# Kernel with a WKV scan, a shared MLP and routed experts: the first two elements in a written order, a second numerator buffer, clearing in five parts

**Profile.** One profiled execution on the slowest core, in us unless ns is written; L12 is line 12 of the kernel. 1 busy time (PEld: TensorE's weight loads), 2 busy tenths in 40 slices (PEclk: granted clock), 3 DMA queues, 4 the chain that ended last, 5 costly groups with the idle time before them and its releaser, 6 DMA issues.

```text
span 1229.3 us, 26044 instructions
## 1 busy us (share of the span) xinstructions
PE 1153.9 (94%) x8284; PEld 805.0 (65%) x8284; DVE 705.1 (57%) x1385; ACT 489.3 (40%) x901; POOL 632.7 (51%) x754
## 2 busy tenths in 40 slices
PE   1487999999999999999999989999999999999998
PEld 1375777777777777777777767566666666666653
DVE  5776887787787787787887866222232222222112
ACT  5664453353353343443444344233333333333220
POOL 7886557357457456456457543344444444444320
PEclk9987999999999999999999989999999999999999
DMA  8465334333343333343443323989999999998739
GB/s 233 105 173 140 86 67 93 90 72 91 84 88 75 80 86 81 74 91 80 102 100 71 61 64 65 213 170 180 171 170 174 175 171 165 180 163 135 127 52 318
DMA packets 295942, 150.98 MB, mean 123 GB/s; under 512 B 236061, under 2 KB 260661, under 8 KB 295712
## 3 DMA queue, kind: packets, MB, share of 16 engines
q1 hardware_dynamic: 276960, 112.24, 40.3%
q0 software_dynamic: 18048, 37.47, 17.4%
q10 hardware_dynamic: 832, 0.02, 0.0%
HBM read 77.17 MB, written 52.31 MB: 105 GB/s over the span
## 4 chain that ended last, share of the span: by engine, by line
PE 82%; DVE 6%; issue 3%; DMA 2%; ACT 1%; POOL 1%; SPq 1%; DVEq 0%; POOLq 0%; ACTq 0%
PE PU L1074 30%; PE PU L1182 16%; PE PD L1107 13%; PE PD L1203 11%; PE PL L1182 5%; PE PR L1193 2%; DMA xT<-wkv 1%; PE PR L1217 1%; PE PT L1217 1%; PE PD L1217 1%; DVE wkv L1332 1%; PE PT L998 1%; DVE wkv L1349 1%; DVE srng L1367 1%; DMA k_d<-wkv 0%
## 5 line engine op out<-in xcount | busy, mean ns | idle before, releaser
L1074 PE MATMUL PU<-xT,wreg 128*128 128x256 f16 x4224 | 506.2, 276 | 3.5 <-DVE srng L1367 1.7
L1074 PEld LDWEIGHTS PU<-xT,wreg 128*128 128x128 f16 x4224 | 415.5, 99 | 85.2 <-issue 4.6
L803 POOL DMA_INDIRECT moe_d<-wkv,acc x71 | 112.1, 1578 | 216.8 <-ACT wkv L978 214.4
L1182 PE MATMUL PU<-acc,wkv 128*128 x1284 | 214.5, 312 | 0.0
L1107 PE MATMUL PD<-wreg,hreg 128*128 128x512 f16 x858 | 206.5, 379 | 0.3 <-issue 0.3
L1182 PEld LDWEIGHTS PU<-acc,wkv 128*128 128x128 f16 x1284 | 125.2, 98 | 69.3
L1604 DVE TENSOR_TENSOR wkv<-PR,wkv 128x384 f16<-128x384 f32 x71 | 39.6, 558 | 208.0 <-ACT wkv L972 154.5
L884 ACT ACTIVATE srng<-PU 128x256 f32<-128x256 f32 x176 | 66.9, 380 | 216.5 <-PE PU L1074 188.7
L1203 PE MATMUL PD<-acc,wkv 128*128 (+1 forms) x639 | 149.6, 379 | 1.5 <-DVE wkv L1604 1.5
L684 POOL TENSOR_TENSOR hreg<-srng,hreg 128x256 f16<-128x256 f32 x165 | 119.4, 728 | 43.2 <-ACT hreg L900 42.3
L1107 PEld LDWEIGHTS PD<-wreg,hreg 128*128 128x128 f16 x858 | 83.8, 98 | 74.1 <-issue 0.9
(11 more groups left out here) (178 smaller groups left out, 1340.4 us busy)
## 6 DMA issues: line engine op xcount, KB each, us to landing
wreg<-in_L_ffn_w_up_gate SPq DMA_DIRECT2D x48, 176.0 KB
acc<-in_x SPq DMA_DIRECT2D x32, 256.0 KB, 3.3
xhl_d<-wkv SPq DMA_DIRECT2D x32, 256.0 KB, 2.4
wkv<-in_ctx SPq DMA_DIRECT2D x112, 64.0 KB, 2.5
k_d<-wkv SPq DMA_DIRECT2D x28, 256.0 KB
wkv<-k_d SPq DMA_DIRECT2D x112, 64.0 KB
moe_d<-acc SPq DMA_DIRECT2D x13, 512.0 KB
out<-moe_d SPq DMA_DIRECT2D x2, 3328.0 KB, 21.0
```

Of the source, the lines that this page charges most:

```text
L803: pool.indirect_dma_start(out=moe_d, out_offset=bass.IndirectOffsetOnAxis(ap=didx[:, t:t + 1], axis=0), in_=ostage[t % 3], in_offset=None, ...
L1074: mm = pe.matmul(PU[r][:, gu * UN:(gu + 1) * UN], sU[:, m, gu, a, kt, :], xT[:, u.par, b, kt, :], start=(kt == 0 and a + b == 0), stop=(kt ...
L1182: mm = pe.matmul(up_set[t % 2][gu][:, 0:I], xgT[:, t % 4, a, kt, :], weights(h, ((gu * 2 + b) * KT + kt) * I, P, I), start=(kt == 0 and a ...
```

**Timings so far.**

- median of 3 runs: 1225.95 us (1223.76 to 1226.49)
- profiled execution: 1231.09 us, span 1229.3 us
- TensorE busy: 1153.9 us (94%)
- VectorE, ScalarE, GpSimd busy: 705.1, 489.3, 632.7 us
- mean granted TensorE clock: 0.988

**Task.**

```python
def wkv(time_decay, time_first, k, v):       # k = layernorm(x), v = ctx
    # aa, bb decay by exp(-exp(time_decay)) each step and take in exp(k)*v and exp(k)
    # y_t = (aa + exp(u + k_t) * v_t) / (bb + exp(u + k_t))
x = x + tanh(g_xattn) * wkv(decay, first, layernorm(x), ctx)
xn = layernorm(x)                             # 4096 tokens x 512
shared = (silu(xn @ Wg) * (xn @ Wu)) @ Wd     # 512 -> 2 x 1408 -> 512
routed = top-2 of 8 experts, 512 -> 2 x 352 -> 512, at most 1280 tokens for each expert
out = x + tanh(g_ffn) * (shared + routed)
```

**Modification.** The steps of units -2 and -1 are replaced on GpSimd, ScalarE, TensorE and VectorE by a function `prologue` that writes their order out; the sync engine, which issues the loads, keeps its steps. Tiles 0 and 2 get a numerator and denominator buffer of their own in a part of the hidden buffer that is free until step 7 of element 0; tile 1 no longer waits for tile 0's buffer. The low part of the first up weight is made by VectorE and not by GpSimd, with a semaphore of its own. The tables of the weights' splits and of the down weights' loads change. The one clearing DMA of 2560 KB in step 7 of element 0 becomes five of 512 KB in steps 1, 4, 5, 6 and 9 of element 1.

```diff
--- before.py
+++ after.py
@@ -94,16 +94,15 @@
 }
-UP_HI_AT = {(-2, 5): [0], (-2, 7): [1], (-2, 8): [2], (-2, 10): [3], (-1, 1): [4], (-1, 4): [5], (-1, 5): [6],
-            (-1, 6): [7], (-1, 9): [8], (-1, 10): [9], (0, 1): [10]}
-UP_LO_AT = {(-2, 7): [0], (-2, 9): [1], (-1, 2): [2], (-1, 4): [3], (-1, 5): [4], (-1, 9): [5], (-1, 10): [6],
-            (0, 0): [7], (0, 2): [8], (0, 4): [9], (0, 5): [10]}
-DN_HI_AT = {(0, 5): [0], (0, 6): [1], (0, 7): [2], (0, 9): [3], (0, 10): [4, 5], (1, 0): [6], (1, 1): [7],
-            (1, 3): [8], (1, 5): [9], (1, 6): [10]}
-DN_LO_AT = {(0, 7): [0], (0, 8): [1], (0, 9): [2], (0, 10): [3], (1, 0): [4, 5], (1, 2): [6, 7], (1, 4): [8],
-            (1, 5): [9], (1, 7): [10]}
+UP_HI_AT = {(0, 0): [7], (0, 1): [8], (0, 2): [9], (0, 3): [10]}
+UP_LO_AT = {(0, 0): [6], (0, 1): [7], (0, 2): [8], (0, 4): [9], (0, 5): [10]}
+DN_HI_AT = {(0, 7): [0], (0, 8): [1], (0, 9): [2], (0, 10): [3], (1, 0): [4], (1, 1): [5], (1, 2): [6], (1, 3): [7],
+            (1, 4): [8], (1, 5): [9], (1, 6): [10]}
+DN_LO_AT = {(0, 8): [0], (0, 10): [1], (1, 0): [2], (1, 1): [3], (1, 2): [4], (1, 3): [5], (1, 4): [6], (1, 5): [7],
+            (1, 6): [8], (1, 7): [9], (1, 8): [10]}
 W_LOAD_AT = {(-2, 6): [4, 5], (-2, 9): [6, 7], (-1, 1): [8], (-1, 2): [9, 10]}
-D_LOAD_AT = {(0, 3): range(0, 4), (0, 4): range(4, 8), (0, 5): range(8, JT)}
+D_LOAD_AT = {(-1, 9): range(0, 4), (0, 0): range(4, 8), (0, 1): range(8, JT)}
+ZERO_AT = {(1, 1): 0, (1, 4): 1, (1, 5): 2, (1, 6): 3, (1, 9): 4}
 
@@ -222,6 +221,7 @@
         nd = carve(2 * D).rearrange("p (n k t) -> p n k t", n=2, k=KT)
+        nd_first = hreg[:, HW - 4 * D:HW].bitcast(F32).rearrange("p (n k t) -> p n k t", n=2, k=KT)
         decay = carve(KT * SEG).rearrange("p (k s) -> p k s", k=KT)
@@ -357,7 +357,7 @@
         wd_in = [sem(f"wd_in{r}") for r in range(JT)]
-        wu_sc = sem("wu_sc"); wu_hi = sem("wu_hi"); wu_lo = sem("wu_lo")
+        wu_sc = sem("wu_sc"); wu_hi = sem("wu_hi"); wu_lo = sem("wu_lo"); wu_lo0 = sem("wu_lo0")
         wd_sc = sem("wd_sc"); wd_hi = sem("wd_hi"); wd_lo = sem("wd_lo")
@@ -400,14 +400,22 @@
 
+        def nd_of(c):
+            return nd_first if isinstance(c, int) and c in (0, 2) else nd
+
+        def before(c):
+
+            return (None, None, 1, 2)[c] if isinstance(c, int) and c < 4 else c
+
         block = es.enter_context(nc.Block())
...
         dn_v = s_dn.rearrange("(j p) c -> p j c", p=P)
-        MOE_PARTS = FIRST_HELD + 1
-        EARLY_PARTS = 11
+        MOE_PARTS = FIRST_HELD + len(ZERO_AT)
+        EARLY_PARTS = 10 + len(ZERO_AT)
+        assert (HTILES + 4) * P == len(ZERO_AT) * UN
         up_set = [(PU[0], PU[1]), (PU[2], PL)]
@@ -474,6 +482,12 @@
                              acc[:, bass.ds(u.v * UT * D, UT * D)].rearrange("p (j d) -> p j d", j=UT)).then_inc(moe_started, 16)
+
+            def clear_rows(n):
+                lo = NTOK - HTILES * P + n * UN
+                sp.wait_ge(pmade, PMADE)
+                sp.dma_start(moe_d[lo:lo + UN, :].rearrange("(p a) (b c) -> p (a b) c", p=P, c=P),
+                             zeros[:, :].unsqueeze(1).to_broadcast([P, UT * KT, P])).then_inc(moe_started, 16)
 
@@ -510,16 +524,15 @@
                                 sp.wait_ge(wd_lo, 5 if u.v == 1 and k == 0 else 6 if u.v == 1 else JT)
-                                sp.wait_ge(wu_lo, JT)
+                                sp.wait_ge(wu_lo0, 1)
+                                sp.wait_ge(wu_lo, JT - 1)
                             load_x(v.shift(2), k)
...
                         load_d(j)
-                    if key(u, s) == (0, 7):
-                        sp.wait_ge(pmade, PMADE)
-                        sp.dma_start(moe_d[NTOK - HTILES * P:NTOK + 4 * P, :].rearrange("(p a) (b c) -> p (a b) c", p=P, c=P),
-                                     zeros[:, :].unsqueeze(1).to_broadcast([P, (HTILES + 4) * KT, P])).then_inc(moe_started, 16)
+                    if key(u, s) in ZERO_AT:
+                        clear_rows(ZERO_AT[key(u, s)])
 
@@ -644,21 +657,21 @@
                                    ALU.mult)
-                if not first:
-                    pool.wait_ge(y_done, c)
-                pool.tensor_tensor(nd[:, 1], ekv, e12[:, 1, :].unsqueeze(2).to_broadcast([P, KT, P]),
+                if before(c) is not None:
+                    pool.wait_ge(y_done, before(c))
+                pool.tensor_tensor(nd_of(c)[:, 1], ekv, e12[:, 1, :].unsqueeze(2).to_broadcast([P, KT, P]),
                                    ALU.mult).then_inc(k2_ready, 1)
...
                 pool.wait_ge(scanned_d, c + 1)
-                pool.tensor_tensor(nd[:, 1], nd[:, 1], scan_out[:, 1, :, 0:P], ALU.add).then_inc(summed_d, 1)
+                pool.tensor_tensor(nd_of(c)[:, 1], nd_of(c)[:, 1], scan_out[:, 1, :, 0:P], ALU.add).then_inc(summed_d, 1)
 
...
                 pool.wait_ge(scanned, c + 1)
-                pool.tensor_tensor(nd[:, 0], nd[:, 0], scan_out[:, 0, :, 0:P], ALU.add).then_inc(summed, 1)
+                pool.tensor_tensor(nd_of(c)[:, 0], nd_of(c)[:, 0], scan_out[:, 0, :, 0:P], ALU.add).then_inc(summed, 1)
 
@@ -756,8 +769,31 @@
 
-            unit(Unit(0, -2), 1)
-            for v in range(-1, 2):
+            def prologue():
+                inv_std(0, 0)
+                factors(0)
+                inv_std(0, 1)
+                add_den(0)
+                factors(1)
+                add_num(0)
+                inv_std(0, 2)
+                split_up_lo(1)
+                add_den(1)
+                add_num(1)
+                inv_std(1, 0)
+                factors(2)
+                split_up_lo(2)
+                inv_std(1, 1)
+                inv_std(0, 3)
+                add_den(2)
+                add_num(2)
+                inv_std(0, 4)
+                split_up_lo(3)
+                split_up_lo(4)
+                split_up_lo(5)
+
+            prologue()
+            for v in range(2):
                 unit(Unit(0, v))
@@ -890,12 +926,14 @@
                     elif u.fixed and u.v == 1:
-                        act.wait_ge(wu_lo, JT)
+                        act.wait_ge(wu_lo, JT - 1)
                     elif buf < 2:
...
                         act.wait_ge(moe_started, 16 * MOE_PARTS)
+                if u.fixed and u.v == 0 and m == (HW - 4 * D) // (2 * UN):
+                    act.wait_ge(y_turned, 3)
                 act.wait_ge(h_ready, n + 1)
...
@@ -943,8 +979,29 @@
 
-            unit(Unit(0, -2), 1)
-            for v in range(-1, 2):
+            def prologue():
+                norm_k(0)
+                exp_k(0)
+                gate_factors()
+                norm_k(1)
+                split_up_hi(0)
+                exp_k(1)
+                split_up_hi(1)
+                norm_k(2)
+                split_up_hi(2)
+                split_up_hi(3)
+                split_up_hi(4)
+                exp_k(2)
+                norm_x2(Unit(0, 0), 0)
+                split_up_hi(5)
+                norm_x2(Unit(0, 0), 1)
+                norm_k(3)
+                exp_k(3)
+                split_up_hi(6)
+                norm_k(4)
+
+            prologue()
+            for v in range(2):
                 unit(Unit(0, v))
@@ -1023,7 +1080,7 @@
                     pe.wait_ge(ek_ready, c + 2)
-                turn(PT, nd[:, 0].rearrange("p k t -> p (k t)")).then_inc(y_turned, 1)
+                turn(PT, nd_of(c)[:, 0].rearrange("p k t -> p (k t)")).then_inc(y_turned, 1)
 
@@ -1059,7 +1116,7 @@
                 if u.fixed and u.v == 0:
-                    pe.wait_ge(wu_lo, m + 1)
+                    pe.wait_ge(*((wu_lo, m) if m else (wu_lo0, 1)))
                 free = ring_of(u, m)
...
@@ -1150,8 +1203,21 @@
             pe.transpose(PR[:, 0:2 * KT], tab_rows, ident[0:2 * KT, 0:2 * KT]).then_inc(tab_turned, 1)
-            unit(Unit(0, -2), 1)
-            for v in range(-1, 2):
+            def prologue():
+                first, second = Unit(0, 0), Unit(0, 1)
+                for k in range(UT):
+                    turn_k(first, k)
+                    turn_v(first, k)
+                turn_y(first, 0)
+                turn_k(second, 0)
+                turn_v(second, 0)
+                turn_y(first, 1)
+                logits(first, 0)
+                turn_k(second, 1)
+                logits(first, 1)
+
+            prologue()
+            for v in range(2):
                 unit(Unit(0, v))
@@ -1292,16 +1358,16 @@
                     dve.memset(scan_in[:, :, :, 0], 0.0).then_inc(carried, 1)
-                    dve.memset(nd[:, 1, :, 0], 1.0).then_inc(nd_ready, 1)
+                    dve.memset(nd_of(c)[:, 1, :, 0], 1.0).then_inc(nd_ready, 1)
                 else:
...
                 dve.wait_ge(nd_ready, c + 1)
-                if not (u.fixed and u.v == 0 and k == 0):
-                    dve.wait_ge(y_turned, c)
-                dve.tensor_tensor(nd[:, 0], v, nd[:, 1], ALU.mult).then_inc(d_used, 1)
+                if before(c) is not None:
```

(48 more changed lines are left out.)

**After the run.** Change in run time: -0.53%.

The changed kernel takes 1218.83 us (median of 6 runs, 1217.98 to 1219.78) against 1225.55 us before (6 runs). The ratio is 0.9947 with a 95% interval of 0.9934 to 0.996: faster by 6.7 us, half a percent, and not by the 17 us forecast. 1218.83 lies just inside the upper end of the forecast range, 1219, but the change that was measured is less than half of the one forecast.

The account below looks back on a forecast made before the run. TensorE was taken as the bound once it has its first full element. Terms of 8 + 4 + 5 = 17 us, perhaps 2 more for the clock and 2 off for side work, gave 1209 us, 17 less, range 1201 to 1219.

Parts of the forecast that it names:

- The clearing: Ahead of tile 3's logits: moving the 2.5 MB clearing behind element 0, cut in five, removes about 8 us.
- The early loads: Sync engine's issue queue: down weights' loads leaving from between two tiles' transposes brings the late transpose forward by up to 4 us.
- The sooner start: Prologue: written order and second numerator buffer let tile 1 scan while tile 0 is divided; element 0 starts 5 us sooner.
- The side work: Elements 0 and 1: side work pressed into less time makes some steps wait for weights' low parts; 2 us taken off.
- The clock: TensorE's granted clock, 0.84 in the stretch with the gap and 1.00 later: perhaps 2 us gained.
- A reading that was off: TensorE in the kernel before: 94% busy, with nearly all of its idle time before 102 us.

**Why the prediction was wrong.**

**The main cause.** The kernel is 6.7 us faster because the transposing DMA of tile 3 no longer stands right behind a clearing of 2560 KB. Before, the clearing was issued at 88.88 us and the transpose at 89.63; the transpose took 8.85 us to issue, TensorE idled 10.23 us, and the logits came at 101.42. After, it takes 1.26 us and they come at 92.18. Cutting and moving the clearing alone, in the old order and with the old loads, gave 1218.56 us, as much as the whole change (1218.83), against 1225.8 before.

The Trainium skill bears on this: "DMA: Bandwidth & Descriptors", section "Queues, rings and completion order", has each DMA engine consume the descriptors of one ring in their order. The traces fit this, though they show the time to issue and not the descriptors: the same transpose took 8.85 us to issue when it came 0.75 us behind the clearing, 3.79 when 6.0 us behind, and 1.26 with none ahead.

**The clearing, forecast at 8 us: right.** The step was that the clearing, issued just ahead of the transpose, holds it and TensorE back, and that moving it away gives 8 us. It is the one step that held: by itself it gave 7.3 us. The whole change has the logits 9.2 us sooner, and 6.7 remain at the end, since TensorE then waits for VectorE in element 1 (1.84, 1.77 and 0.73 us), which it did not before. With the clearing kept in one piece and only moved from step 7 of element 0 to step 4 of element 1 the kernel took 1220.4 us, so most of the term is the place and not the cut.

**The early loads, forecast at 4 us more: wrong.** The step was that the down weights' loads hold the late transpose back. But before, VectorE's split of tile 3 ended at 88.1 us and the transpose was issued at 89.6, so the queue could give 1.5 us at most. Nor was there a gap left to earn it in: 8 and 4 us are 12, and TensorE idled 10.23. With the clearing in five parts alone it idled 0.82 us ahead of the same logits, and with the loads early too not at all. That kernel took 1219.4 us, no less than the 1218.6 with the five parts alone. What they do is another thing: they bring the clearing's own issue forward. With the order and the loads of the change and the single clearing left in its old step, the clearing was issued at 83.05 us and not 88.88, and the kernel took 1219.5 us. So the two terms, 8 and 4 us, were added though they remove the same wait; together they are worth no more than the first alone, because below that wait lie VectorE's split, which ends near 88 us, and the end of TensorE's own work of element 0, near 91.5.

**The sooner start, forecast at 5 us: wrong twice.** It came out as 1.3 us (51.36 to 50.10), and even that does not reach the end. Its size, as the rows show it, with no run for each part: the written order lets tile 1 start its scans before tile 0 is summed, but puts the sum and the split of tile 0 behind them (tile 0's logits go from 35.20 to 42.08 us), gives VectorE the first weight's low part (2.03 us) ahead of the first division, and has the scans of tile 2 ahead of the split of tile 1. Its worth: element 0 is 11 steps of 2.78 us, 30.6 us, in a stretch of 42 us, so its start is not what bounds it. The logits of tile 2 came at 73.59 before and at 74.50 after, in spite of the sooner start. Two runs show this. With two more weights' low parts made in GpSimd's idle time element 0 started 2.0 us later, and the kernel took 1216.8 us, not slower. With tile 1's split put ahead of tile 2's scans it started at the same 50.0 us, tiles 2 and 3 were 3.2 us later, and the kernel took 1222.7 us, 3.9 us slower. The end follows the chain through tiles 2 and 3, and not the start; but it does not follow the logits of tile 3 alone. In the kernel with the single clearing left in its old step these came 3.6 us later than in the whole change, with tile 2 at its place, and 0.7 us of it were left in the medians.

**The side work, taken off at 2 us: near in size, wrong in its path.** The step was that some steps of elements 0 and 1 would wait for low parts of weights. The trace of the changed kernel shows no wait of TensorE for one. But the side work costs something: the start of element 0 is 1.3 us sooner than before, the logits of tile 2 are 0.9 us later (74.50 against 73.59), so 2.2 us are lost between the two. GpSimd's rows of the changed kernel in the first half of element 0:

```profile
50.27 6.77 POOL L687 TENSOR_TENSOR wreg<-acc,wreg 128x1024 f16<-128x1024 f32 x3
...
58.43 2.13 POOL L687 TENSOR_TENSOR wreg<-acc,wreg 128x1024 f16<-128x1024 f32 x1
60.51 1.04 POOL L658 TENSOR_TENSOR wkv<-wkv,e 128x512 f32<-128x512 f32 x1
...
62.64 0.22 POOL L642 TENSOR_SCALAR ve<-mv 128x1 f32<-128x1 f32 x1
...
64.67 2.12 POOL L687 TENSOR_TENSOR wreg<-acc,wreg 128x1024 f16<-128x1024 f32 x1
```

It stands nearly without a gap. Only 3 of the 11 weights' low parts are made before element 0 starts, one of them by VectorE, where it was 5; the other 8 (L687) are in element 0. The second normalisation of tile 2 (from 62.64) stands behind four of them, and its transpose can only follow. With two of them made sooner that normalisation started 1.6 us sooner on ScalarE, and the logits came 1.15 us sooner for tile 2 and 0.4 for tile 3. So GpSimd is one part of this chain. But it does not explain the 2.2 us: in spite of it the normalisation of tile 2 starts sooner in the changed kernel (64.83) than before (66.05). The loss comes right behind it, on ScalarE and VectorE. The kernel before, ScalarE and then VectorE:

```profile
66.05 0.81 ACT L863 ACTIVATE wkv<-acc,nmr,rstd 128x512 f32<-128x512 f32 x1 [3.33 <-POOL nmr L633]
...
67.78 0.36 ACT L884 ACTIVATE srng<-PU 128x256 f32<-128x256 f32 x1
```

```profile
68.52 1.82 DVE L1349 TENSOR_TENSOR wkv<-wkv 128x512 f16<-128x512 f32 x1
```

And the changed kernel, ScalarE and then VectorE:

```profile
64.83 0.81 ACT L899 ACTIVATE wkv<-acc,nmr,rstd 128x512 f32<-128x512 f32 x1 [6.09 <-POOL nmr L646]
...
66.26 1.04 ACT L876 ACTIVATE hreg<-hreg 128x1024 f32<-128x1024 f32 x1
67.33 1.06 ACT L878 ACTIVATE wreg<-hreg 128x1024 f16<-128x1024 f32 x1
...
68.60 0.36 ACT L920 ACTIVATE srng<-PU 128x256 f32<-128x256 f32 x1
```

```profile
68.99 0.42 DVE L1437 SCALAR_TENSOR_TENSOR srng<-PU,srng 128x256 f32<-128x256 f32 x1 [4.35 <-ACT srng L920]
69.34 1.86 DVE L1415 TENSOR_TENSOR wkv<-wkv 128x512 f16<-128x512 f32 x1
```

The change moved a weight's high part (L876 and L878, 2.1 us) in between the normalisation of tile 2 and the MLP step (L920). VectorE waits 4.35 us for that step, and its split of tile 2 (L1415) stands behind it in its order. So the split starts at 69.34, where it was 68.52 before, though the normalisation was 1.2 us sooner. This is read from the rows; no run took that high part away.

**The clock, forecast at 2 us: nothing came of it at the late logits.** Before, the granted clock was 0.54 from 101.6 to 108.0 us, near the lower of its two levels (1.2 of 2.4 GHz), behind the idle time of 10.23 us; in the whole change and with the clearing alone in five parts it was 1.00 in the same stretch of work. With the clearing alone, the 33 matmuls behind these logits took 3.90 us in place of 6.59, but the next turn then waited 2.48 us for VectorE. From the logits to that turn it was 6.59 us, against 6.66 before: TensorE waits for VectorE there, and the faster matmuls only lengthen that wait.

**A reading that was off.** The forecast took nearly all of TensorE's idle time in the kernel before to lie before 102 us. By its busy time in stretches it is 55.7 of 75.4 us, three quarters. The largest part of the rest lies from 600 to 800 us, and the change leaves it as it was (TensorE busy 188.1 us there before and 188.0 after).

**What to carry to other kernels.**

Don't add the gains of parts that remove the same wait: find, for the instruction that is released late, the next wait below the one removed (here the split on VectorE that ended at 88.1 us, 1.5 us ahead of the late issue), and cap the sum there and at the idle time that there is to earn (here 10.23 us, where 12 were added up). Don't put a large clearing or store just ahead of a latency-critical small transfer in one issue queue. Cutting it in five and moving it into the next element brought 7.3 us; moving it there whole brought 5.4, and freeing the queue so that it left 5.8 us sooner in its old step 6.3 (with the new order). A sooner start of a stage that takes longer than its own work (42 us for 30.6) was worth nothing here, because the waits inside it stayed. And when side work is moved into a stage, look at what stands behind it in each engine's order: 2.1 us of it on ScalarE turned a lead into a lag.

**What the runs showed of the hardware.**

In these runs a backlog shows as issue time of whatever comes next, be it a transpose or plain loads: behind a clearing of 2560 KB one transposing DMA, issued 0.75 us after it, took 8.85 us to issue in place of 1.27, and four block loads, issued 3.4 us after it, 8.48 us in place of 2.64.

A small VectorE copy can cost nearly as much as the GpSimd instruction that it meets. VectorE's rows in the changed kernel:

```profile
24.08 2.09 DVE L1364 COPY wkv<-wkv 128x8 f32<-128x8 f32 x1
...
36.14 2.61 DVE L1415 TENSOR_TENSOR wkv<-wkv 128x512 f16<-128x512 f32 x1
...
45.94 0.67 DVE L1415 TENSOR_TENSOR wkv<-wkv 128x512 f16<-128x512 f32 x1
...
62.64 0.16 DVE L1364 COPY wkv<-wkv 128x8 f32<-128x8 f32 x1
```

And GpSimd's:

```profile
23.58 2.56 POOL L687 TENSOR_TENSOR wreg<-acc,wreg 128x1024 f16<-128x1024 f32 x1
...
35.63 2.57 POOL L687 TENSOR_TENSOR wreg<-acc,wreg 128x1024 f16<-128x1024 f32 x1
```

The copy of 8 columns takes 0.16 us alone and 2.09 under GpSimd's split, ending with it (26.17 and 26.14 us); VectorE's own split takes 0.67 alone and 2.61 under the other, ending 0.55 us behind it. The Trainium skill, "SBUF — State Buffer", section "SBUF: two separate sides", has a VectorE operation in a two-port mode, or one with two SBUF inputs against a GpSimd operation that reads SBUF, share a pair of ports with GpSimd: whichever starts first holds it for its whole instruction, and the other is blocked. These two pairs agree; both lie on the prologue's chain to element 0.
